# Choosing whom the experts keep: a capacity search over lanes of experts, and one over tiles of experts

## The chip, the cores and the metric

The kernel runs on one core of a Trainium2 chip. Its engines are TensorE (PE, with its weight loads PEld), VectorE (DVE), ScalarE (ACT), GpSimd (POOL) and SyncE (SP), which here only issues transfers. The metric is the device time of one execution in microseconds (us); lower is better.

## The reference

32 images of 3 x 224 x 224 and 32 texts of 128 tokens give 32 batches of 196 + 128 = 324 tokens of 192 numbers, 10,368 tokens in all. A windowed attention block and a switch layer with 8 experts follow:

```python
h = tokens(x); h = concatenate([h, txt], axis=1)
h = h + attention(layernorm(h))              # 12 heads, window of 64
h = h + switch(layernorm(h))

def switch(x):
    xf = x.reshape(-1, D);  N = 10368;  capacity = int(1.25 * N / E)     # 1620
    probs = softmax(xf @ switch_w + switch_b)
    prob_max = max(probs);  routes = argmax(probs)
    # rank of a token among those of its expert, by falling prob_max, ties by token number
    keep = rank < capacity
    y = where(keep, expert[routes](xf), xf)  # w1, exact gelu, w2
    return y * prob_max
```

Which tokens of an expert lie within its capacity is the part that the change deals with.

## The kernel before

The program has two loops and a stretch between them.

**The batches.** `body(i, ...)` of each engine works on three batches at a time: the attention of batch i, the output projection of i-1 and the routing of i-2, with the tokens of the next batch filled in. DVE's `route` and `place` find the expert of each token, its probability and its slot: tokens of an expert lie one behind another in a DRAM buffer XS ("dispatched"), with `CAPR` rows for each expert. POOL's `scatter` (lines 602 to 609) sends the rows (`ROW`: the token, its statistics, its probability, its number) there with three indirect transfers a batch, addressed by `SLI`. In its next `body` `second(a, 0)` of DVE waits for these (`s_scat`) before it writes ROW again. `place` also writes the probabilities, spread by expert, to `PME` (line 1486).

**The stretch between** (DVE lines 1555 to 1618). DVE builds the table of tiles `TBI` on one partition: for each of NT = 88 tiles of 128 tokens its first row in XS and its expert. Then it looks, for all 8 experts at once, for the probability TAUL at which just the capacity is reached: 27 steps of halving (`count_step`), each of which counts with a reduction over 128 partitions (16 lanes an expert) x 768 columns how many probabilities lie above MID; PE adds the lanes of an expert (`blkh`, line 1159), and DVE moves the bounds. 14 further steps over the token numbers of those at the bound (KEY) find IDXL, up to which ties are kept. Two matmuls spread both bounds to all partitions, and LIM holds them.

The keys came by DRAM: at the end of the batches SP stores PME and loads it by lanes (PX). Behind that, in SP's order, stand the loads of the expert weights W1 and W2 (lines 522 to 528), then the padding rows of XS and the first tiles' rows. ACT rounds W1 and W2 to high parts (lines 838 to 841; it waits for W1, for the last row and for all scatters), and POOL subtracts them for the low parts (lines 643 to 645), 16 parts each. W1 lies in the place of the image and projection buffers, W2 in that of the first batch buffers, the high parts of W1 over H, R, XN, V, ROW and others.

**The expert loop.** For each of 88 tiles PE makes both layers (three matmuls for each product of high and low parts), ACT the gelu. DVE's `compare` sets a tile's probabilities and token numbers against its expert's bounds, POOL's `factors` makes from that, in four small operations, the weights c1 (expert) and c2 (the token itself) for `residual_part` and `combine`. PE enters this loop when all 16 low parts are there.

The order of the work is the order of the code on each engine; engines wait for each other by semaphores written by hand.

## Time and profile before

| | us |
|---|---|
| median of 3 runs | 1473.91 |
| lowest and highest | 1467.74, 1475.31 |
| the profiled execution | 1464.26 |
| its span, first to last instruction | 1462.5 |
| PE busy | 1296.4 (89%) |
| DVE busy | 1102.5 (75%) |
| POOL busy | 613.9 (42%) |

The span is what the trace covers. The busy shares are means over stages with different limits, so the stages must be read one by one: the page's slices show where PE stands still, the windows how busy each engine is in a stretch, the timeline what one engine does there, in brackets how long it stood idle before and what ended that.

### The profile page before, as it was taken

What the parts mean: (1) busy time and instruction counts of PE and PEld (TensorE: products, weight loads), DVE (VectorE), ACT (ScalarE), POOL (GpSimd) and SP (SyncE); (2) the same over time, 40 slices, a digit from 0 to 9 for tenths busy, and PEclk for the clock granted to TensorE, in tenths of its full rate; (3) what the DMA queues carried; (4) which work ended last, traced back from release to release, by engine and by line L of the source; (5) the groups of instructions that cost most, each with busy time, mean ns of one, the idle gap of its engine ahead of it and who ended that gap; (6) DMA issues with size and microseconds to landing.
All of it is one profiled execution on the core that took longest, in us unless ns stands there. A gap on an engine that the chain in (4) does not pass through costs nothing.

```text
span 1462.5 us, 48172 instructions
## 1 busy us (share of the span) xinstructions
PE 1296.4 (89%) x15571; PEld 1165.9 (80%) x15572; DVE 1102.5 (75%) x3729; ACT 707.2 (48%) x1306; POOL 613.9 (42%) x1101
## 2 busy tenths in 40 slices
PE   4799999999999999999999997000799999999996
PEld 4678888888888888888888886000799999999996
DVE  6367777777777777777777874788688888888885
ACT  0356556565575665656656553050344444444442
POOL 6214333343333433334333331194355555555554
PEclk9699999999999999999999997555899999999998
DMA  7121222212222122221222210750011111111110
GB/s 180 47 57 51 69 62 66 69 45 73 62 66 67 47 73 62 65 67 49 73 62 62 65 33 27 177 162 0 18 45 44 43 43 42 40 42 43 41 42 29
DMA packets 68639, 88.04 MB, mean 60 GB/s; under 512 B 13024, under 2 KB 58474, under 8 KB 68609
## 3 DMA queue, kind: packets, MB, share of 16 engines
q1 hardware_dynamic: 59778, 71.22, 18.1%
q0 software_dynamic: 8832, 16.45, 3.6%
q8 instruction: 16, 0.26, 0.1%
q14 instruction: 13, 0.11, 0.0%
HBM read 53.17 MB, written 18.44 MB: 49 GB/s over the span
## 4 chain that ended last, share of the span: by engine, by line
PE 77%; DVE 8%; issue 8%; ACT 3%; DVEq 1%; POOL 0%; DMA 0%; POOLq 0%; ACTq 0%
PE HX L1190 13%; PE G L900 10%; PE G L936 6%; PE ST L999 6%; PE YX L1213 6%; PE Y L1013 6%; PE ST L991 4%; PE TX L1201 4%; PE YX L1219 4%; DVE MX L1396 3%; PE ST L958 3%; ACT PR L709 3%; PE G L885 2%; PE G L886 2%; PE ST L966 2%
## 5 line engine op out<-in xcount | busy, mean ns | idle before, releaser
L1396 DVE TENSOR_REDUCE MX<-ST 108x4 f32<-108x468 f32 x288 | 167.3, 635 | 18.2 <-PE ST L966 14.1
L709 ACT ACTIVATE PR<-ST 117x1296 f32<-117x1296 f32 x96 | 120.2, 1253 | 108.3 <-PE ST L999 108.3
L900 PE MATMUL G<-WEH,imgH 121*108 121x194 f32 x512 | 139.8, 273 | 0.3 <-DVE WP L1331 0.3
L866 ACT CAST HTH<-TX 128x384 fp32r<-128x384 f32 x176 | 75.8, 482 | 131.7 <-PE TX L1201 131.7
L900 PE MATMUL G<-WEH,imgL 121*108 121x194 f32 x512 | 133.5, 261 | 0.0
L900 PE MATMUL G<-WEL,imgH 121*108 121x194 f32 x512 | 133.1, 260 | 0.0
L1013 PE MATMUL Y<-V,PR 117*54 117x17 f32 x4608 | 132.7, 203 | 0.5 <-DVE ysb L1414 0.5
L1013 PEld LDWEIGHTS Y<-V,PR 117*54 117x54 f32 x4608 | 123.2, 130 | 11.5 <-issue 0.7
L582 POOL TENSOR_TENSOR gpause<-neghalf 128x1 f32<-128x1 f32 x120 | 23.3, 194 | 256.9 <-DVE TK L1489 156.9
L854 ACT ACTIVATE HS<-HX 128x768 f32<-128x768 f32 x89 | 72.3, 812 | 112.2 <-PE HX L1190 112.2
L617 POOL TENSOR_TENSOR imgL<-img,imgH 121x1568 fp32r<-121x1568 f32 x32 | 113.4, 3545 | 29.7 <-DVE XN L1373 29.6
L607 POOL DMA_INDIRECT dispatched<-ROW,SLI x96 | 98.6, 1027 | 40.9 <-issue 40.9
L1213 PE MATMUL YX<-W2HL,HTH 128*128 x528 | 113.2, 348 | 0.0
L681 POOL DMA_INDIRECT out_dram<-OT,OI x88 | 90.7, 1030 | 51.1 <-issue 51.1
L999 PEld LDWEIGHTS ST<-arena,KT 32*117 32x117 f32 x2304 | 86.7, 177 | 30.8 <-issue 30.8
L1686 DVE TENSOR_TENSOR HTL<-TX,HTH 128x384 fp32r<-128x384 f32 x176 | 89.9, 552 | 22.5 <-ACT HTH L866 21.7
L999 PE MATMUL ST<-arena,KT 32*117 32x108 f32 x2304 | 103.4, 271 | 0.0
L1159 PE MATMUL TX<-CN,blkh 128*128 128x1 f16 x41 | 7.6, 185 | 98.4 <-DVE arena L1592 98.4
L900 PEld LDWEIGHTS G<-WEH,imgH 121*108 121x108 f32 x512 | 91.6, 179 | 2.4 <-DVE WP L1331 0.4
L900 PEld LDWEIGHTS G<-WEL,imgH 121*108 121x108 f32 x512 | 90.9, 178 | 0.0
L900 PEld LDWEIGHTS G<-WEH,imgL 121*108 121x108 f32 x512 | 90.9, 178 | 0.0
L598 POOL TENSOR_TENSOR ve<-ROW,epsc 128x3 f32<-128x3 f32 x32 | 6.2, 195 | 198.6 <-DVE ROW L1436 198.6
(265 smaller groups left out, 3788.4 us busy)
## 6 DMA issues: line engine op xcount, KB each, us to landing
img<-in_x SPq DMA_DIRECT2D x32, 741.1 KB
scratch<-dispatched SPq DMA_DIRECT2D x92, 102.0 KB, 1.9
V<-VT SPq DMA_DIRECT2D x32, 258.2 KB
W<-in_w SPq DMA_DIRECT2D x4, 1152.0 KB
W<-in_w SPq DMA_DIRECT2D x8, 576.0 KB, 9.7
V<-VT SPq DMA_DIRECT2D x32, 129.1 KB
WS<-in_wtok SPq DMA_DIRECT2D x5, 726.0 KB
V<-VT SPq DMA_DIRECT2D x32, 100.4 KB
```

Source lines behind the costliest of these rows:

```text
L607: gp.indirect_dma_start(XS[:, :], bass.IndirectOffsetOnAxis(ap=SLI[0:ROWS[j], j:j + 1], axis=0), ROW[0:ROWS[j], j, :], None, bounds_check= ...
L617: nc.gpsimd.tensor_tensor(cut(imgL[:, :, 0:NPATCH]), img[:, :, :], imgH[:, :, 0:NPATCH], ALU.subtract).then_inc(g_il, 1)
L681: gp.indirect_dma_start(out, bass.IndirectOffsetOnAxis(ap=OI[:, u:u + 1], axis=0), OT[:, u, :], None, bounds_check=N - 1, oob_is_err=False ...
L709: nc.scalar.activation(PR[:, j % 2, :, :, :, :, :].rearrange("p m o g s q -> p m (o g s q)"), ST[0:KW, :, 0:8 * QB], ACT.Exp).then_inc(a_e ...
L900: mm(G[0:HT, 0, PLACE * j:PLACE * j + D + 2], cut(a[:, k, HT * j:HT * j + HT]), cut(w[:, k, :]), start=(k == 0 and a is imgH and w is WEH) ...
L936: last = mm(G[0:HC, (2, 3, 0, 1)[n], 0:T], cut(w[:, c, HC * n:HC * n + HC]), cut(xs[:, :]), start=(m == 0), stop=(m == len(SPLIT) - 1))
L999: last = mm(ST[0:KW, r, place:place + 2 * QB], KT[32 * r:32 * r + 32, g, QB * t:QB * t + KW], QD[32 * r:32 * r + 32, :, g, QB * t:QB * t + ...
L1013: last = mm(Y[64 * s:64 * s + QB, (HD + 1) * h:(HD + 1) * (h + 1)], PR[:, j % 2, h % HG // 2, s, h // HG, h % 2, :], V[:, 2 * j + s, (HD + ...
L1190: last = mm(HX[:, 2 * v + half, 0:FF // 2], cut(x[0:r, v, c, :]), cut(w[0:r, c, bass.ds(e, 1), half * (FF // 2):(half + 1) * (FF // 2)]), ...
L1213: mm(YX[:, 0:2 * D], cut(HTH[:, f, :]), cut(W2HL[:, bass.ds(e, 1), f, :, :].rearrange("p o s d -> p (o s d)")), start=(f == 0), stop=(f == ...
L1396: v.tensor_reduce(M[:, u, :, r, :], ST[0:2 * QB, r, 0:4 * KW].rearrange("p (t g k) -> p t g k", t=2, g=2), AX_X, ALU.max, negate=True).the ...
L1686: v.tensor_tensor(cut(HTL[:, 3 * b:3 * b + 3, :]), TX2[:, b, 0:384].rearrange("p (f n) -> p f n", f=3), HTH[:, 3 * b:3 * b + 3, :], ALU.su ...
```

## The change

**The keys.** `place` no longer fills PME. It writes a pair (probability, token number) into FT, and POOL's new `find` sends these pairs with three more indirect transfers a batch to a buffer of their own, PXS ("found"), by the same slots as the rows; a batch's finds stand behind its scatters, for the last batch ahead of them. `place` waits for the finds of the batch before (`s_find`). PXS is zeroed at the start from R by three transfers of SP, for which ACT waits (`s_zero`). At the end POOL gathers PXS by tiles: partition k holds the 128 pairs of tile k (PT, 88 x 256). POOL's finds, scatters and the gather:

```python
def find(a):
    for j in range(3):
        gp.indirect_dma_start(PXS[:, :], IndirectOffsetOnAxis(ap=SLI[0:ROWS[j], j:j + 1], axis=0),
                              FT[0:ROWS[j], j, :], None, ...).then_inc(s_find, 16)
```

**The search.** The 27 steps stay, on 88 partitions x 128 columns; PE's matrix `same` adds the tiles of one expert. The 14 index steps go. Instead, a running sum (scan) over the ties of a tile and a matmul with `lower` for the tiles before place each tie, and GT holds for every token its weights: probability if kept, and the rest. Two transposes turn them so that tile k's weights are column k of GATE.

**The expert loop.** `fetch` copies a tile's column of GATE to c12; `compare` and `factors` go.

**The table** is built with a tile on each partition (columns of 8) and turned by two matmuls.

**The weights.** W1 is loaded behind the last projection (`p_qkv`), W2 behind the last output projection (`p_proj`). ACT makes two of W1's high parts before the exponentials of the last batch; DVE subtracts the first four low parts ahead of the search, POOL the other twelve behind the gather. PE enters the expert loop after W1's parts, and waits for W2's at the first second layer.

```diff
@@ sync
+            for at in range(0, words, 3 * D):
+                sp.dma_start(flat[:, at:at + n], R[...][:, 0:n]).then_inc(s_zero, 16)
             load_txt(0)
...
-            sp.wait_ge(d_row, NB)
-            sp.dma_start(PD.rearrange("e p g -> p e g"), PME[:, :, :]).then_inc(s_pd, 16)
-            sp.dma_start(TX, numbers).then_inc(s_px, 16)
-            sp.wait_ge(s_pd, 16)
-            sp.dma_start(PX, PD.rearrange("e (a b) g -> (e a) (b g)", b=SPAN)).then_inc(s_px, 16)
+            sp.wait_ge(p_qkv, 6 * NB)
             (loads of W1)
+            sp.wait_ge(p_proj, 3 * NB)
             (loads of W2)
@@ gpsimd
-            for n, (high, low, weights) in enumerate(parts):
-                gp.wait_ge(a_split, n + 1)
+            gp.wait_ge(d_idx, 1)
+            gp.wait_ge(s_find, 48 * NB)
+            gp.wait_ge(g_r2, NB)
+            nc.gpsimd.tensor_tensor(ve2[:, :], epsc[:, :], epsc[:, :], ALU.add).then_inc(g_hold, 1)
+            gp.indirect_dma_start(PT, None, PXS.rearrange("(k n) w -> k (n w)", n=128), ...).then_inc(s_px, 16)
+            for n, (high, low, weights) in enumerate(parts[DVE_PARTS:]):
+                gp.wait_ge(a_split, DVE_PARTS + n + 1)
                 nc.gpsimd.tensor_tensor(cut(low), weights, high, ALU.subtract).then_inc(g_split, 1)
...
-                nc.gpsimd.tensor_copy(lim[:, u:u + 1, :], LIM[:, bass.ds(e, 1), :])
+                nc.gpsimd.tensor_copy(c12[:, u:u + 1, :], GATE[:, bass.ds(k, 1), :])
-                    factors(k + 1, (u + 1) % 4)
@@ scalar
             body(NB, False, True, True, False, False)
+            act.wait_ge(s_exp, 16 * EXP_LOADS)
+            act.wait_ge(s_set, 16 * SET_LOADS)
+            act.wait_ge(p_pv, 3 * NB)
+            act.wait_ge(d_h2, 3 * NB)
+            for high, _, weights in parts[0:EARLY_PARTS]:
+                copy(cut(high), weights).then_inc(a_split, 1)
             body(NB + 1, False, False, True, False, False)
...
             act.wait_ge(d_row, NB)
-            act.wait_ge(s_scat, 48 * NB)
             for n, (high, _, weights) in enumerate(parts):
+                if n < EARLY_PARTS:
+                    continue
+                if n == 5:
+                    act.wait_ge(s_scat, 48 * NB)
@@ vector, place
+                if not (isinstance(a, int) and a == 0):
+                    dve.wait_ge(s_find, 48 * a)
+                link(v.reciprocal(FT[:, :, 0], ES[:, :]))
...
-                v.tensor_tensor(PME[...], OH[:, :, :], wide(ROW[:, :, DX + 2]), ALU.mult)
+                v.tensor_copy(FT[:, :, 1], TK[:, :])
@@ vector, behind the table
+            for n, (high, low, weights) in enumerate(parts[0:DVE_PARTS]):
+                dve.wait_ge(a_split, n + 1)
+                v.tensor_tensor(cut(low), weights, high, ALU.subtract).then_inc(d_split, 1)
@@ vector, search (88 partitions in place of 128, 128 columns in place of 768)
-            dve.wait_ge(s_px, 32)
+            dve.wait_ge(s_px, 16)
             with dve.Fori(0, TAU_STEPS // 9) as n:
...
-            v.tensor_scalar(GE, PX, TAUL[:, 0:1], -float(SKIP) - 1.0, ALU.is_gt, ALU.mult)
-            link(v.scalar_tensor_tensor(KEY, PX, TAUL[:, 0:1], TX, ALU.is_equal, ALU.mult))
-            link(v.scalar_tensor_tensor(KEY, KEY, float(SKIP), GE, ALU.add, ALU.add))
-            with dve.Fori(0, IDX_STEPS // 7) as n:
-                for m in range(7):
-                    count_step(n * 7 + (TAU_STEPS + m), KEY, ALU.is_lt, ALU.is_le, IDXL)
+            v.tensor_scalar(GE, PX, TAUL[0:NT, 0:1], 0.0, ALU.is_gt, ALU.add, accum_out=CN[0:NT, :])
+            v.tensor_scalar(EQT, PX, TAUL[0:NT, 0:1], 0.0, ALU.is_equal, ALU.add, accum_out=TIES).then_inc(d_cn, 1)
+            link(v.tensor_tensor_scan(KEY, ones[0:NT, :], EQT, 0.0, ALU.mult, ALU.add))
+            dve.wait_ge(p_cnt, TAU_STEPS + 1)
+            link(v.tensor_scalar(INC[0:NT, :], TX2[0:NT, 0, 0:1], -1.0, float(CAP), ALU.mult, ALU.add))
+            link(v.tensor_tensor(INC[0:NT, :], INC[0:NT, :], TX2[0:NT, 0, 1:2], ALU.subtract))
+            link(v.scalar_tensor_tensor(KEY, KEY, INC[0:NT, 0:1], EQT, ALU.is_le, ALU.mult))
+            link(v.tensor_tensor(KEY, KEY, GE, ALU.add))
+            link(v.tensor_tensor(GT[:, 0, :], KEY, PX, ALU.mult))
+            v.tensor_tensor(GT[:, 1, :], PX, GT[:, 0, :], ALU.subtract).then_inc(d_key, 1)
+            dve.wait_ge(p_gate, 1)
+            v.tensor_copy(GATE[:, 0:NT, :], ...).then_inc(d_lim, 1)
```

POOL between the last batch's rows (L582 is `hold`) and the expert weights, before (the number behind a name is the shape that is written):

```order
L598 TENSOR_TENSOR ve<-ROW,epsc 128x3
L600 TENSOR_TENSOR ROW<-ve,neghalf 128x3
L582 TENSOR_TENSOR gpause<-neghalf 128x1
L607 DMA dispatched<-ROW,SLI 84096x204 x3
L645 TENSOR_TENSOR W1L<-W,W1H 96x1536 x4
L645 TENSOR_TENSOR W1L<-W,W1H 97x1536 x4
L645 TENSOR_TENSOR W2HL<-W,W2HL 128x6x192 x8
```

POOL in the same place now, with L608 the finds and L661 the gather:

```order
L602 TENSOR_TENSOR ve<-ROW,epsc 128x3
L604 TENSOR_TENSOR ROW<-ve,neghalf 128x3
L586 TENSOR_TENSOR gpause<-neghalf 128x1
L608 DMA found<-FT,SLI 84096x2 x3
L619 DMA dispatched<-ROW,SLI 84096x204 x3
L660 TENSOR_TENSOR ve<-epsc 128x3
L661 DMA arena<-found,GI 88x256
L667 TENSOR_TENSOR W1L<-W,W1H 97x1536 x4
L667 TENSOR_TENSOR W2HL<-W,W2HL 128x6x192 x8
```

The finds stand ahead of the last scatters, the gather behind them, and POOL's first subtraction, twelve in place of sixteen, behind all of it.

DVE from the last batch's slots to the first reduction of the search, before:

```order
L1485 CAST SLI<-SLF 128x3
L1486 TENSOR_TENSOR PME<-OH,ROW 128x3x8
L1488 COPY ROW<-TK 128x3
L1489 TENSOR_SCALAR TK<-TK 128x3
L1556 TENSOR_SCALAR NTE<-BASE 128x8
...
L1564 TENSOR_TENSOR AE<-AE,cst 1x8
L1571 TENSOR_TENSOR arena<-cst,FE 1x736
L1572 TENSOR_TENSOR arena<-cst,FI 1x736
L1573 TENSOR_TENSOR arena<-arena 1x736
...
L1580 CAST TBI<-TBF 1x184
L1585 MEMSET TAUL 128x1
...
L1592 TENSOR_SCALAR arena,CN<-arena,MID 128x768
```

DVE in the same place now (L1610 are the low parts):

```order
L1508 CAST SLI<-SLF 128x3
L1509 COPY FT<-TK 128x3
L1510 COPY ROW<-TK 128x3
L1511 TENSOR_SCALAR TK<-TK 128x3
L1578 TENSOR_SCALAR NTE<-BASE 128x8
...
L1594 TENSOR_REDUCE arena<-arena 92x1
L1595 TENSOR_REDUCE arena<-arena 92x1
...
L1601 TENSOR_SCALAR TBI<-TX 1x184
L1603 TENSOR_SCALAR same<-TX,arena 88x88
...
L1610 TENSOR_TENSOR W1L<-W,W1H 96x1536 x4
L1613 MEMSET TAUL 128x1
...
L1620 TENSOR_SCALAR arena,CN<-arena,MID 88x128
```

The eight wide operations on one partition are gone, four low parts of W1 stand ahead of the search, and a reduction has 128 columns.

ACT at the end of the batches, before:

```order
L709 ACTIVATE PR<-ST 117x1296 x3
L718 COPY YT<-G 96x108 x2
L718 COPY YT<-ST 96x108 x4
L781 ACTIVATE EL<-LS 128x24 x2
L841 CAST W1H<-W 96x1536 x4
L841 CAST W1H<-W 97x1536 x4
L841 CAST W2HL<-W 128x6x192 x8
```

Its rows up to the last attention are the same now, and then:

```order
L714 ACTIVATE PR<-ST 117x1296 x3
L723 COPY YT<-G 96x108 x2
L723 COPY YT<-ST 96x108 x4
L786 ACTIVATE EL<-LS 128x24
L842 CAST W1H<-W 96x1536 x2
L786 ACTIVATE EL<-LS 128x24
L853 CAST W1H<-W 96x1536 x2
L853 CAST W1H<-W 97x1536 x4
L853 CAST W2HL<-W 128x6x192 x8
```

Two of W1's high parts moved ahead of the last exponentials (EL).

## Rows read from the trace of the kernel before

**Rows 1.** The page, PE's busy tenths in 40 slices of the span

```profile
PE   4799999999999999999999997000799999999996
```

**Rows 2.** Windows over the whole program: busy time and instructions of each engine

```profile
core 0: us, PE busy (x) PEld busy (x) DVE busy (x) ACT busy (x) POOL busy (x), PEclk, DMA share, GB/s
60.00:909.00 849.00, 832.62 (x12506) 715.22 (x12507) 633.64 (x2284) 506.07 (x924) 302.41 (x340) 0.99 0.22 60
...
934.00:988.00 54.00, 5.00 (x27) 2.79 (x27) 43.77 (x162) 19.61 (x16) 34.89 (x12) 0.50 0.69 185
...
1053.00:1440.00 387.00, 387.00 (x2652) 382.81 (x2651) 318.14 (x996) 159.63 (x331) 209.32 (x663) 1.00 0.14 42
```

**Rows 3.** Timeline, DVE, one search step: start, duration, line, operation, out, in

```profile
959.91 1.01 DVE L1592 TENSOR_SCALAR_CACHE_REDUCE arena<-arena,MID 128x768 f32<-128x768 f32 x1
...
961.90 1.01 DVE L1592 TENSOR_SCALAR_CACHE_REDUCE arena<-arena,MID 128x768 f32<-128x768 f32 x1
```

**Rows 4.** Timeline, DVE, from the end of the 27 steps to LIM

```profile
988.30 5.28 DVE L1607 TENSOR_SCALAR arena<-arena,TAUL 128x768 f32<-128x768 f32 x1 [0.21 <-DVE TAUL L1597]
...
1000.36 1.01 DVE L1592 TENSOR_SCALAR_CACHE_REDUCE arena<-arena,MID 128x768 f32<-128x768 f32 x1 [0.22 <-DVE arena L1612]
...
1030.06 0.17 DVE L1618 COPY LIM<-TX 128x16 f32<-128x16 f32 x1 [1.11 <-PE TX L1164]
```

**Rows 5.** Timeline, DVE, from the last row's slot to the first search step

```profile
923.50 0.17 DVE L1489 TENSOR_SCALAR TK<-TK 128x3 f32<-128x3 f32 x1
...
925.19 0.16 DVE L1564 TENSOR_TENSOR AE<-AE,cst 1x8 f32<-1x8 f32 x1
925.38 0.91 DVE L1571 TENSOR_TENSOR arena<-cst,FE 1x736 f32<-1x736 f32 x1
...
933.67 1.01 DVE L1592 TENSOR_SCALAR_CACHE_REDUCE arena<-arena,MID 128x768 f32<-128x768 f32 x1 [0.23 <-DVE MID L1587]
```

**Rows 6.** Timeline, POOL: one pass of the batches, then the last scatters and weights

```profile
788.62 0.20 POOL L598 TENSOR_TENSOR ve<-ROW,epsc 128x3 f32<-128x3 f32 x1 [5.98 <-DVE ROW L1436]
...
791.01 0.70 POOL L587 TENSOR_TENSOR trstd<-tvar,neghalf 108x2 f32<-108x2 f32 x1 [1.22 <-DVE tvar L1343]
...
924.57 1.05 POOL L607 DMA_INDIRECT dispatched<-ROW,SLI  x1 [0.64 <-issue]
...
927.46 1.48 POOL L607 DMA_INDIRECT dispatched<-ROW,SLI  x1 [0.30 <-issue]
953.11 27.18 POOL L645 TENSOR_TENSOR W1L<-W,W1H 96x1536 fp32r<-96x1536 f32 x8 [24.18 <-ACT W1H L841]
980.25 22.36 POOL L645 TENSOR_TENSOR W2HL<-W,W2HL 128x1152 fp32r<-128x1152 f32 x8
```

**Rows 7.** Timeline, SP and ACT: the weights' transfers, the last exponentials, W1's high parts

```profile
895.88 0.78 SPq L490 DMA_DIRECT2D MM<-mT  x1
...
928.08 2.35 SPq L524 DMA_DIRECT2D W<-in_w  x4
...
920.50 0.22 ACT L781 ACTIVATE EL<-LS 128x24 f32<-128x24 f32 x1 [13.32 <-DVE LS L1460]
951.56 11.09 ACT L841 CAST W1H<-W 96x1536 fp32r<-96x1536 f32 x8 [30.83 <-DMA W<-in_b]
```

**Rows 8.** Landings of the scatters' tile, issues from 0 to 900, then 895 to 950

```profile
DMA to landing us min/median/max: 2.5/2.6/3.3
...
DMA to landing us min/median/max: 2.6/3.1/8.5
```

**Rows 9.** Timeline, DVE: the wait for a scatter near the end of the batches

```profile
916.18 0.91 DVE L1426 TENSOR_TENSOR ROW<-G,R 108x200 f32<-108x200 f32 x3 [6.22 <-DMA dispatched<-ROW,SLI]
```

**Rows 10.** Timeline, the start of the program: DVE and ACT

```profile
41.70 1.76 DVE L1316 TENSOR_TENSOR WEL<-WE,WEH 121x1552 fp32r<-121x1552 f32 x1
...
38.57 0.51 ACT L816 CAST WAH<-WA 128x384 fp32r<-128x384 f32 x1 [4.02 <-DMA B<-in_b]
...
44.72 1.51 ACT L695 ACTIVATE sq<-img 121x1568 f32<-121x1568 f32 x1 [3.31 <-issue]
```

More of the change, by code:

```diff
@@ L272, in build @@
         ROW = batch("ROW", [128, 3, RW])
-        PME = batch("PME", [128, EXPERTS, TILES])
+        utrib = batch("utrib", [128, 128], BF16)
         batch_turn.close()
@@ L609, in scatter @@
                                           oob_is_err=False).then_inc(s_scat, 16)
+                if not last_one:
+                    find(a)
             def image_low(i):
@@ L618, in image_low, with body @@
                                         ALU.subtract).then_inc(g_il, 1)
-            def body(i, back, do_route, more, more2):
+            def body(i, back, do_route, more, more2, last_one=False):
                 if do_route:
-                    scatter(i - 2)
+                    scatter(i - 2, last_one)
                 if back:
@@ L1206, in layer2 @@
                 e = pe.value_load(TBI[0:1, 1, bass.ds(k, 1)], min_val=0, max_val=EXPERTS - 1)
-                if not (isinstance(k, int) and k == 0):
+                if isinstance(k, int) and k == 0:
+                    pe.wait_ge(g_split, len(parts) - DVE_PARTS)
+                else:
                     pe.wait_ge(d_out, k)
@@ new lines, in _ @@
+            v.tensor_scalar(GI[0:NT, :], COL[0:NT, 0:1], 1.0 / 128, None, ALU.mult).then_inc(d_idx, 1)
+            dve.wait_ge(p_col, 1)
+            v.tensor_scalar(TBI[0:1, :, :], TX2[0:1, 1, 0:256].rearrange("p (w n) -> p w n", w=2)[:, :, 0:NTP],
+                            1.0, None, ALU.mult).then_inc(d_tab, 1)
+            v.tensor_scalar(same[0:NT, 0:NT], TX2[0:NT, 1, 128:128 + NT], COL[0:NT, 1:2], None, ALU.is_equal)
+            link(v.tensor_scalar(lower, TX2[0:NT, 1, 128:128 + NT], COL[0:NT, 1:2], None, ALU.is_equal))
```

193 lines of the change are left out of this document (94 added, 99 removed).

## Prediction

> **What bounds the kernel now.** I read the page's slices first. PE stands at 8 or 9 tenths nearly throughout, except for a hole of about four slices of 36.6 us [rows 1]. The windows then say what each stretch hangs on [rows 2]. From 60 to 909 us PE is busy for 832.6 of 849 us, and from 1053 to 1440 for all of 387: these two stages last as long as PE's work lasts, whatever other engines save. In the hole between them, from 934 to 988, PE is busy for 5.0 of 54 us and DVE for 43.8. There one DVE chain sets the pace, with a short matmul as an answer in each step. The expert loop needs the result of that chain (LIM at 1030.06, [rows 4]), so a microsecond taken out of the chain is a microsecond of the span. The question is only how long the new chain is, and when it can begin.
>
> **The search itself.** One step lasts 1.99 us from reduction to reduction, 1.01 of it the reduction over 768 columns [rows 3]. A DVE operation on 8 columns takes 0.16 us and one on 736 takes 0.91 [rows 5], so a column costs 0.75 / 728 = 1.03 ns. The new reduction has 128 columns, 640 fewer: 0.66 us less, a step of 1.33 us. The first 27 steps lasted from 933.67 to 988.30 (54.6 us with the two turns of the loop); now 54.6 - 27 x 0.66 = 36.8 us. The three full-width operations that build KEY (988.30 to 1000.36, 12.1 us) and the 14 index steps with the broadcast (1000.36 to 1030.06, 29.7 us) go altogether [rows 4].
>
> What replaces them has no row: two reductions, a scan, four operations of 128 columns, four small ones, and two answers of PE. I take 0.16 + 128 x 1.03 ns = 0.29 us for each of eight operations, and for each answer the part of a step that isn't its reduction, 0.98 us: 8 x 0.29 + 2 x 0.98 = 4.3 us. The lower end is 3 us, if the chain overlaps as the small operations of a step do. The upper end is 18 us, if each of the five operations with two SBUF inputs waits for one of POOL's subtractions of 2.8 us [rows 6], and I keep it for the first rival. Search and end: 36.8 + 4.3 = 41.1 us, where 933.67 to 1030.06 was 96.4.
>
> **When it begins.** I count from the moment t at which the last batch's rows are placed (before: 923.67, the end of the first row of [rows 5]).
> DVE: the table took from there to 933.67, 10.0 us, eight operations of 736 columns on one partition. The new table is about 22 operations of 8 to 88 columns; some 17 wait for the one ahead (0.2 us from start to start) and there is one answer of PE (0.98 us), so 4.5 us, and 5.5 with the two 88-column matrices. Behind it DVE now makes four low parts of 1536 columns. The start of the program shows one of 1552 columns in 1.76 us while POOL stood still [rows 10]: 4 x 1.76 = 7.0. DVE is ready at t + 12.5, and at most one POOL subtraction of 3.4 us later.
> POOL: from t to its first issue takes 0.9 us, and issues follow each other every (927.46 - 924.57) / 2 = 1.45 us [rows 6]. There are now six, finds first: t + 9.6. Then it waits for the finds to land, issues the gather (about 1.5 us with a small operation ahead), and the gather lands. An indirect transfer landed in 2.6 us (the median) in the calm part of the program and in up to 8.5 near the weight loads [rows 8]: t + 13.7 to t + 19.6. I take t + 16, nearer to the calm value, because the loads of W2 should be almost through by then.
>
> **How t moves.** The W1 loads no longer wait for the last row. They go out behind SP's last transfer of the batches at 895.88 instead of at 928.08, and by the 23.5 us that they took (until ACT began at 951.56) they land at about 920 [rows 7]. Three things sit beside them that had quiet queues before. DVE waited 6.2 us for the scatter of the last batch but one and went on at 916.18 [rows 9]; by the two landing times of [rows 8] that comes 0 to 5.9 us later. ACT must make two W1 copies (11.09 / 8 = 1.4 us each) after the loads and before the exponentials that it did at 920.50 [rows 7]: 0 to 2.6 us, and not added to the first, because these copies also wait for what that scatter releases. And the last row now waits for the finds of the batch before, 3 issues of 1.3 us later than its scatter: 0 to 2 us. I take 4 us together, bounds 0 to 7: t = 927.7.
>
> The search begins at 927.7 + 16 = 943.7, and GATE is there at 943.7 + 41.1 = 984.8, where LIM ended at 1030.2: **45.4 us** out of the chain.
>
> **What lies beside other work.** In each of 30 passes POOL issues three finds more, about 3 x 1.3 = 3.9 us; its idle time ahead of the next operation there was 5.98 us [rows 6], so 2 us of cover remain. DVE gets one more reciprocal of 3 columns, and a copy in place of a product, some 0.05 us a pass; whether that reaches PE no row shows, so I book 1 us in all (0 to 3). The three comparisons on DVE and the four products on POOL for each of 88 tiles go, and give nothing, since PE is busy for 387 of 387 us there [rows 2]. The new zero writes (0.67 MB) queue behind the set-up loads, which ended at 38.57; ACT needs them at 44.72, so 6 us cover the 3.4 that 0.67 MB take at the rate of W1 (4.6 MB in 23.5 us) [rows 7, 10]. The split of the weights stays hidden if POOL ends in time: twelve subtractions from about t + 12, 4 x 3.4 + 8 x 2.8 = 36 us [rows 6], so t + 48 = 976, some 9 us ahead of GATE and further ahead of the first second layer. If that cover were gone, each late subtraction would cost its 2.8 us. On POOL they stand behind the wait for the finds and the gather, which is why they begin no earlier; on SP the padding rows and the first tiles stand behind the weights as before, and nobody needs them ahead of GATE.
>
> **The sum.** The profiled span 1462.5 - 45.4 + 1 = 1418.1 us, and with the 1.8 us around it 1419.9 against its own 1464.26. The median of the runs shown is 9.6 us above that execution; on its level the forecast is 1473.91 - 44.4 = 1429.5, and I say 1429. With every bound at its good end (t unmoved, begin at t + 13.7, an end of 3 us, passes unchanged) the saving is 45.4 + 4 + 2.3 + 1.3 = 53; at the bad ends (t + 7, begin 3.6 us later, two blocked operations of 2.8 in the end, 3 us in the passes) it is 45.4 - 3 - 3.6 - 5.6 - 3 = 30. The first on the level of the profiled execution and the second on that of the median: 1411 to 1444.
>
> **Rivals.**
> 1. *DVE and POOL block each other.* POOL subtracts while DVE makes its low parts and perhaps the end of the search. For it: at 988.30, with POOL in its W2 subtractions, 768 columns took 5.28 us [rows 4], where the column rate gives 0.95. Against it: the reductions take 1.01 us beside POOL's W1 subtractions [rows 3, 6], and POOL should be through before the end. Price: four parts that each wait 3.4 us and five operations that each wait 2.8 are 28 us, leaving 17 (time 1457); half of that gives 1443. Chance 0.13. The Trainium skill (SBUF — State Buffer, Who interferes with whom) says that a DVE instruction with two SBUF inputs, or a tensor_scalar in a two-port mode, and a GpSimd instruction that reads SBUF exclude each other, the second waiting for the first to end, and that the form that also writes an accumulator stays out of this; the 5.28 us of a tensor_scalar and the steady 1.01 us agree with it.
> 2. *The pairs arrive late.* The finds' rows land slowly behind W2, and the gather behind them: both at 8.5 us, 10 us more, 1439. For it: DVE's wait at 916.18; against: six transfers of the kind needed 3.1 us in the median even there [rows 8]. Chance 0.12. The Trainium skill (DMA: Bandwidth & Descriptors, Specifications) asks for transfers of at least 512 B, smaller ones being done by read-modify-write; a find writes 8 B a row, and no run here shows such rows.
> 3. *The finds break the batch loop, and the kernel is slower.* POOL's idle 5.98 us, and 1.22 us more ahead of the power for the next batch's tokens [rows 6], hold 7.2 us; three finds fill that from 2.4 us apiece, issue gap included. From there each tenth of a microsecond costs 0.3 us in each of 30 passes, since the next batch's normalisation, for which PE waits, comes later: at 3.0 us a find 30 x 1.8 = 54 us, more than the gain: 1483. Against it: the last scatters of 816 B rows, beside the weight loads, took POOL 1.05 to 1.48 us [rows 6]. Chance 0.04.
> 4. *The gain isn't there*, because POOL's twelve subtractions, or W2, become what the expert loop waits for. They would have to end some 30 us later than worked out: 1465 to 1475. Chance 0.03.
>
> **Chances.** The forecast 0.68; rivals 0.13, 0.12, 0.04 and 0.03. The range for 8 times in 10 runs from 1411 (all good ends, on the level of the profiled execution) to 1446 (takes in the second rival and half of the first). A measurement of this kernel tells about 0.5% (7 us) from no change: faster 0.94, the same 0.02, slower 0.04.
>
> **What would show it.** In the timeline after: reductions of 88x128 about 1.33 us apart, 27 of them, beginning near 944; an end of 4 to 5 us; W1 landed by about 920 and the last row near 928; POOL's last subtraction near 976; PE's busy share in the loop stretches unchanged, with passes of the same length. It is wrong if the steps keep near 2 us, if low parts on DVE take well over 2 us each, if the first reduction stands after 955, or if the passes have grown.

## The result, and the profile of the changed kernel

| | before | changed |
|---|---|---|
| median of 4 runs | 1474.61 | 1449.85 |
| lowest and highest | 1467.74, 1478.58 | 1441.67, 1454.05 |
| the profiled execution | 1464.26 | 1448.23 |
| its span | 1462.5 | 1446.4 |

The ratio is 0.984, with a 95% interval of 0.9808 to 0.9871. The kernel became faster, as forecast, but by 1.6%: 25 us at the median (16 between the profiled executions) where 45 were forecast, and 1449.85 lies above the range of 1411 to 1446.

The span splits at three moments: the first and the last placing of a batch (DVE's last operation on TK), and the end of the bounds (LIM before, GATE now). All instructions that touch TK, one group a row, the times of the first and the last start behind the durations; first the kernel before, then the changed one:

```profile
L1489 DVE TENSOR_SCALAR TK<-TK x32: 168/168/170, 122.4 to 923.5; 128x3 f32<-128x3 f32 x32
```

```profile
L1511 DVE TENSOR_SCALAR TK<-TK x32: 168/168/171, 123.4 to 951.9; 128x3 f32<-128x3 f32 x32
```

| stretch | before | changed | difference |
|---|---|---|---|
| to the first placing | 122.4 | 123.4 | +1.0 |
| first to last placing | 801.1 | 828.5 | +27.4 |
| last placing to the end of the bounds | 106.7 | 57.2 | -49.5 |
| from there to the end of the span | 432.3 | 437.3 | +5.0 |

LIM ended at 1030.23 [rows 4]. The changed kernel's DVE, from the wait for the gather to GATE (timeline; in brackets the idle time before and what ended it):

```profile
957.32 1.74 DVE L1610 TENSOR_TENSOR W1L<-W,W1H 96x1536 fp32r<-96x1536 f32 x1
...
967.61 0.34 DVE L1620 TENSOR_SCALAR_CACHE_REDUCE arena<-arena,MID 88x128 f32<-88x128 f32 x1 [3.52 <-DMA arena<-found,GI]
...
985.60 0.34 DVE L1620 TENSOR_SCALAR_CACHE_REDUCE arena<-arena,MID 88x128 f32<-88x128 f32 x1
986.95 0.34 DVE L1620 TENSOR_SCALAR_CACHE_REDUCE arena<-arena,MID 88x128 f32<-88x128 f32 x1
...
1005.11 0.34 DVE L1635 TENSOR_SCALAR_CACHE_REDUCE arena<-arena,TAUL 88x128 f32<-88x128 f32 x1 [0.22 <-DVE TAUL L1625]
...
1008.75 0.34 DVE L1647 COPY GATE<-TX 128x176 f32<-128x176 f32 x1 [0.65 <-PE TX L1183]
```

So the stretch behind the last placing did what was forecast, and most of the missing gain went in the batch loop. PE's row of the page hardly shows it (nines, as in [rows 1]), but the row of its clock does: three eights among the nines of the loop (a fourth, the 26th digit, is its end).

```profile
PE   5699999999999999999999999601999999999996
...
PEclk9699999899999899899999999855899999999998
```

Windows around the first two of three such places (us, then busy time and instructions of PE, PEld, DVE, ACT, POOL; the granted clock, DMA share, GB/s):

```profile
256.00:270.60 14.60, 13.38 (x171) 11.27 (x171) 11.08 (x35) 5.17 (x8) 7.79 (x9) 1.00 0.34 66
270.80:284.20 13.40, 13.40 (x171) 11.99 (x168) 6.15 (x28) 6.23 (x11) 4.74 (x4) 0.50 0.11 26
284.50:489.00 204.50, 200.28 (x2966) 172.02 (x2966) 154.45 (x565) 120.79 (x220) 97.59 (x108) 1.00 0.27 63
489.30:502.70 13.40, 13.40 (x174) 11.99 (x171) 6.14 (x28) 6.19 (x11) 4.74 (x4) 0.50 0.09 23
```

For 13.65 us TensorE runs at 1.2 in place of 2.4 GHz, in three passes (from 601.8 a third time). Those passes last 33.0 to 33.7 us, between placings at 255.07 and 288.08, for instance; about two thirds of the others last 26.2 to 26.3. V holds the attention's values, MM takes a row of maxima, and H the next batch's texts; SP sends all three (V<-VT, MM<-mT, H<-in_txt). Ahead of the first two stretches PE waited for V, 1.05 and 1.72 us. Ahead of the third it waited 0.32 us for V and then 1.26 us for MM, and the clock fell within that second wait (at 601.8, the wait ended at 602.54). PE's waits for transfers in the loop and DVE's for the texts, in total, number and longest, then the first of the three passes on POOL, SP and PE, and PE's row of the third:

```profile
PE Y L1025 <- DMA V<-VT: 4.9, 6, 1.7
PE ST L1003 <- DMA MM<-mT: 1.6, 2, 1.3
...
DVE BN L1379 <- DMA H<-in_txt: 6.4, 8, 2.0
```

```profile
260.12 0.98 POOL L608 DMA_INDIRECT found<-FT,SLI  x1 [0.30 <-issue]
...
262.02 0.85 SPq L508 DMA_DIRECT2D V<-VT  x1
...
270.09 1.89 PE L1025 MATMUL Y<-V,PR 117*54 117x17 f32 x48 [1.05 <-DMA V<-VT]
...
602.54 0.94 PE L1003 MATMUL ST<-MM,identx 118*117 118x432 bf16 x2 [1.26 <-DMA MM<-mT]
```

SP issues V on time, 6.95 us behind the placing at 255.07 (6.97 in the kernel before), and the finds are issued around it, at 260.12, 261.41 and 262.72. In the kernel before, PE never waited for V or MM in the loop, nor DVE for the texts.

The traces also record each packet of a transfer. V goes in packets of 816 bytes, the texts in packets of 768. Of these, 21,982 between 100 and 870 us in the changed kernel, 198 took over 0.6 us, the longest 3.06; there are some in each of the 28 passes, 11 to 14 us behind the placing. In the kernel before none took over 0.30 us. So the delay is there in every pass, and the six waits for V and two for MM are what shows of it on PE.

### The profile page after: what moved, and what is told of

Same layout as the page of the kernel before. It is cut to its first block and busy times, and to the rows that moved or that the text cites. A ratio compares the mean times of both kernels' runs of the same rounds, so it can differ in the third digit from the quotient of the medians.

```text
span 1446.4 us, 47134 instructions
## 1 busy us (share of the span) xinstructions
PE 1317.0 (91%) x15562; PEld 1185.8 (82%) x15563; DVE 1022.5 (71%) x3422; ACT 707.7 (49%) x1306; POOL 623.1 (43%) x838
## 5 line engine op out<-in xcount | busy, mean ns | idle before, releaser
L1025 PE MATMUL Y<-V,PR 117*54 117x17 f32 x4608 | 139.9, 207 | 5.4 <-DMA V<-VT 4.9
L1025 PEld LDWEIGHTS Y<-V,PR 117*54 117x54 f32 x4608 | 130.3, 136 | 17.5 <-DMA V<-VT 6.0
L1011 PEld LDWEIGHTS ST<-arena,KT 32*117 32x117 f32 x2304 | 89.0, 181 | 31.7 <-issue 31.7
L608 POOL DMA_INDIRECT found<-FT,SLI x96 | 95.8, 998 | 29.6 <-issue 29.6
L1233 PEld LDWEIGHTS YX<-W2HL,HTH 128*128 128x128 f32 x528 | 88.7, 188 | 0.0
```

The costliest lines, as they stand in the source:

```text
L608: gp.indirect_dma_start(PXS[:, :], bass.IndirectOffsetOnAxis(ap=SLI[0:ROWS[j], j:j + 1], axis=0), FT[0:ROWS[j], j, :], None, bounds_check= ...
L1011: last = mm(ST[0:KW, r, place:place + 2 * QB], KT[32 * r:32 * r + 32, g, QB * t:QB * t + KW], QD[32 * r:32 * r + 32, :, g, QB * t:QB * t + ...
L1025: last = mm(Y[64 * s:64 * s + QB, (HD + 1) * h:(HD + 1) * (h + 1)], PR[:, j % 2, h % HG // 2, s, h // HG, h % 2, :], V[:, 2 * j + s, (HD + ...
L1233: mm(YX[:, 0:2 * D], cut(HTH[:, f, :]), cut(W2HL[:, bass.ds(e, 1), f, :, :].rearrange("p o s d -> p (o s d)")), start=(f == 0), stop=(f == ...
```

## The experiments

### What the finds cost: leaving them out

In the kernel's POOL part, `scatter`, and DVE's wait for the finds with them:

```diff
-                if not last_one:
-                    find(a)
 place, DVE:
-                if not (isinstance(a, int) and a == 0):
-                    dve.wait_ge(s_find, 48 * a)
```

> The finds of the first 31 batches are left out (only the last batch's pairs are sent, so the search sees a thirty-second of them). In the trace of the changed kernel the passes without a disturbance last 26.24 us, but PE waits for the V<-VT transfers in six of them, and three stretches of 13.65 us at a granted clock of one half follow. Theory A, the finds' landings get in the way of V<-VT and of the text loads: no wait of PE for V<-VT, no half-clock stretch between 80 and 880 us, the last batch placed near 927 instead of 952, the time about 25 us under the changed kernel's profiled 1448, so near 1423. Theory B, the passes grow from something else of the change (a longer start, the reciprocal and the copy on DVE): the last batch still near 950, the time within 5 us of 1448. Theory C, the half-clock stretches are chance and belong to the chip: they are there as well.

1423.11 us (1421.04 to 1424.23), ratio 0.9671 (0.9623 to 0.9719). PE does not wait for V, no packet of V or of the texts took over 0.44 us, and a window over the loop has the full clock:

```profile
80.00:880.00 800.00, 793.65 (x12051) 684.04 (x12052) 610.31 (x2237) 484.59 (x883) 293.60 (x330) 1.00 0.23 61
```

From the first to the last placing it takes 805.5 us, 4.4 more than the kernel before, all of it in the last two passes:

```profile
L1507 DVE TENSOR_SCALAR TK<-TK x32: 169/169/171, 123.4 to 928.9; 128x3 f32<-128x3 f32 x32
```

B and C fall: the finds are the cause. Whether it is their landing, as theory A has it, or POOL's three issues, this run can't tell; the next three can. Of the 26.7 us between the medians of this kernel and the changed one, the loop holds 23 in the traces (805.5 against 828.5).

### Which property of the finds does it

Three kernels keep the three transfers and their place, and change the rows, in a DRAM buffer of their own (PXW): 512 bytes; 8 bytes, 512 bytes apart; 64 bytes, one behind another. The rows of 512 and of 64 bytes are constants.

```diff
-    gp.indirect_dma_start(PXS[:, :], IndirectOffsetOnAxis(ap=SLI[...]), FT[0:ROWS[j], j, :], ...)
+    512: gp.indirect_dma_start(PXW[:, :], IndirectOffsetOnAxis(ap=SLI[...]), cst[0:ROWS[j], 0:128], ...)
+    8 apart: gp.indirect_dma_start(PXW[:, :], IndirectOffsetOnAxis(ap=SLW[...]), FT[0:ROWS[j], j, :], ...)
+             (DVE: v.tensor_scalar(SLW, SLF, 64.0, None, ALU.mult); PXW has rows of 2 words)
+    64: gp.indirect_dma_start(PXW[:, :], IndirectOffsetOnAxis(ap=SLI[...]), cst[0:ROWS[j], 0:16], ...)
```

> Each find sends 512 bytes of constants a row to a buffer of its own with 512-byte rows, in place of the pair's 8 bytes; the count of transfers, their place in POOL's order and the slots are the same (the search sees zeros). Theory A1, it is the 8-byte writes that hold the DMA engines: V<-VT lands no later than some 13 us after the rows of the pass are placed (without finds 12.05), PE does not wait for it, no half-clock stretch in the loop, the time near 1425. Theory A2, any three more transfers of 108 rows between the scatter and V<-VT do it, by their number or their bytes (0.17 MB more in a pass): V<-VT lands at 13 to 16 us as now or later, PE waits in as many passes or more, 1445 to 1460. Theory B2, it is POOL's time for three more issues: passes as in the changed kernel.

> The finds keep their place in POOL's order and their 8 bytes a row, but each row lands 512 bytes from the next (the slots times 64, one small DVE operation more; the search sees zeros). If the size of a write holds the DMA engines, PE waits for V<-VT in several passes as in the changed kernel (six there) with half-clock stretches, 1440 to 1455. If it is that 8-byte rows of neighbouring slots lie close together and are written at the same time, it is like the kernel with 512-byte rows: no wait, 1423 to 1428.

> The finds send 64 bytes of constants a row to a buffer of 64-byte rows, one behind another (the search sees zeros). If only the size counts and all rows under 512 bytes are alike, as slow as 8-byte rows: waits for V<-VT, 1440 to 1455. If closeness counts, or a size that 64 bytes reach, near 1425.

| rows | median | ratio (interval) | PE's waits for V |
|---|---|---|---|
| 8 bytes, close (the change) | 1449.85 | 0.984 (0.9808 to 0.9871) | 6 |
| 512 bytes | 1425.86 | 0.9694 (0.9619 to 0.977) | none |
| 8 bytes, 512 apart | 1429.09 | 0.9729 (0.9672 to 0.9786) | none |
| 64 bytes, close | 1424.94 | 0.9673 (0.9626 to 0.9719) | none |

Each entry of the last column is from one trace; none of these three has a half-clock stretch between the first placing and 880 us. (The trace with 64-byte rows has one from 79 to 100 us, ahead of the first placing and so of any find.) The whole list of PE's waits in the loop with 8-byte rows 512 bytes apart is one row, of another kind, as short as in the kernel before:

```profile
PE Y L995 <- DVE MX L1418: 4.5, 28, 0.2
```

SP's queue between 100 and 880 us, in the changed kernel and then with the 8-byte rows 512 bytes apart (packets, MB, share of 16 engines' time), shows the same: less was moved in the first, and it took more time.

```profile
q1 hardware_dynamic: 29535, 39.25, 21.9%
```

```profile
q1 hardware_dynamic: 30402, 39.86, 19.2%
```

In none of the three did a packet of V or of the texts take over 0.39 us, although the finds were under way at the same time of the pass (with the 8-byte rows apart from 6.7 to 9.8 us behind the placing, in the changed kernel from 6.7 to 10.0, medians over the passes). So it is neither POOL's three issues nor the size of a row: 8-byte rows delay nothing when they lie apart. It is 8-byte rows of neighbouring slots, many of which are written at the same time. The buffer is another one too, and no run has close 8-byte rows in it; that this matters is not ruled out. The Trainium skill (DMA: Bandwidth & Descriptors, Specifications) gives 512 bytes as the least transfer for full rate and says that below it the DMA does a read-modify-write. Here 64-byte rows and lone 8-byte rows, both far below it, cause no such delay, so that size doesn't tell this harm. How the chip orders writes to neighbouring slots, no run shows.

### Where the finds could stand

Three places in POOL's pass were tried: behind the statistics and ahead of the image's low part; in two gaps (one find behind the second normalisation, two behind `trstd`); and as the last work of the pass, with FT and SLI doubled.

```diff
 body, POOL (late):
                 if more:
                     front(i + 1)
+                if do_route and not last_one:
+                    find(i - 2)
                 if more2:
                     image_low(i + 2)
 split:
+                    find(i - 2, (0,) if more else (0, 1, 2))    ahead of front
 front:
                 nc.gpsimd.tensor_tensor(trstd[...], tvar[...], neghalf[...], ALU.pow).then_inc(g_trstd, 1)
+                if found is not None:
+                    find(found, (1, 2))
 after the image (FT, SLI with one more dimension; w: 0 for even batches, 1 for odd ones):
                 if more2:
                     image_low(i + 2)
+                if do_route and not last_one:
+                    find(i - 2, w)
 place, DVE:
-                    dve.wait_ge(s_find, 48 * a)
+                    dve.wait_ge(s_find, 48 * (a - 1))
```

> The finds of a batch are issued behind POOL's work on the next batch's statistics, ahead of its subtraction of the image's low part, so some 13 us later in the pass; nothing else is changed. Theory A, the finds hurt only because they land while V<-VT and the text loads are under way: passes of 26.2 us throughout, no wait of PE for V<-VT, no half-clock stretch, the last batch placed near 927, about 1423. Rival, POOL's three issues are too much for a pass wherever they stand: the low part of the image or the next wait for the finds becomes late, and the passes stay above 26.8 us on average, 1440 or more.

1595.81 us, ratio 1.0834 (1.0776 to 1.0893): the theory's number falls, though V was not delayed (no packet over 0.42 us). Of the rival the bound holds, and the image's low part did come late, but what that cost is not POOL's time: it is a collision with DVE. One pass on DVE, POOL and PE:

```profile
208.73 3.98 DVE L1475 TENSOR_TENSOR LG<-ROW 128x24 f32<-128x24 f32 x1
```

```profile
209.12 3.54 POOL L629 TENSOR_TENSOR imgL<-img,imgH 121x1568 fp32r<-121x1568 f32 x1
```

```profile
214.56 0.17 PE L1060 MATMUL Y<-OHb,utrib 108*128 108x8 bf16 x1 [3.00 <-DVE OHb L1489]
```

The finds moved POOL's subtraction by some 3 us, on top of DVE's first product of the routing, which then took 3.98 us instead of 0.18 and ended with the subtraction. PE stood 3 us in 24 passes up to 900 us, the clock fell in most passes, and passes lasted 29 to 35 us. The Trainium skill (SBUF — State Buffer, Who interferes with whom) says that a DVE instruction with two SBUF inputs and a GpSimd instruction that reads SBUF exclude each other; the trace agrees, as the product takes both of its inputs from ROW.

> The finds stay 8 bytes a row, but each stands in a gap of POOL's: the first one behind the power for the second normalisation, the other two behind the power for the next batch's tokens, where POOL waits 2.9 us for DVE. Nothing of POOL's later work moves by more than 0.3 us. They are issued from about 12 us behind the placing of the rows, when V<-VT has landed. Theory: the 8-byte rows hurt only what is under way when they land. Then the passes last 26.2 to 26.3 us throughout, PE does not wait for V<-VT, no half-clock stretch in the loop, POOL's subtraction of the image's low part stays clear of DVE's routing products (0.18 us each, not 3.98 as with the finds moved behind the statistics), and the time is that of the kernel without finds, 1423 to 1427. Rival: 8-byte rows cost wherever they land, or the shifted statistics come late to DVE: passes above 26.8 us on average, 1440 or more.

1459.69 us, ratio 0.9922 (0.9896 to 0.9948), slower than the changed kernel. PE no longer waits for V, but in its place, in nearly every pass, for the next batch's tokens:

```profile
PE G L934 <- DVE XN L1396: 13.7, 28, 0.7
```

```profile
355.45 1.19 POOL L610 DMA_INDIRECT found<-FT,SLI  x1 [0.23 <-issue]
356.94 0.99 POOL L610 DMA_INDIRECT found<-FT,SLI  x1 [0.30 <-issue]
357.96 0.20 POOL L596 TENSOR_TENSOR ve<-MV,epsc 128x3 f32<-128x3 f32 x1
358.24 0.88 POOL L598 TENSOR_TENSOR rstd<-ve,neghalf 128x3 f32<-128x3 f32 x1
```

POOL's `ve` now starts without a gap before it: the two finds filled that gap and more. The passes grew to 26.8 us, 17 us over the loop, with a few half-clock stretches on top. The last pass took 25.7 us, in the changed kernel 19.0, for in it DVE waited for the finds of the batch before, which POOL issued only at 948.57 to 951.21:

```profile
957.84 0.18 DVE L1501 RECIPROCAL FT<-ES 128x3 f32<-128x3 f32 x1 [7.28 <-DMA found<-FT,SLI]
```

The second half of this run's rival holds, and with it what the third rival of the prediction named: the next batch's normalisation comes later. Its first half does not, as no packet of V or of the texts took over 0.28 us. The expected shift of 0.3 us was too small.

> FT and SLI exist twice, by even and odd batches, so that a batch's finds may land a pass later; POOL issues them as the last work of its pass, behind the subtraction of the image's low part, in the gap in which it waited 3 to 4 us for the next placing. Nothing that POOL does for the next batch's statistics moves (with the finds in the gap ahead of them the passes were 26.80 us, as DVE waited for rstd). The 8-byte rows land around the next placing, ahead of V<-VT. Theory: what the finds cost is only what they collide with, so passes of 26.2 to 26.3 us, no wait of PE for V<-VT or for DVE XN, and 1423 to 1428. Rival: they now collide with what is under way there, the scatters' rows and the first two MM<-mT transfers: PE waits for MM<-mT, half-clock stretches follow, 1435 or more.

1426.34 us, ratio 0.9711 (0.967 to 0.9752). No wait for V, for MM or for XN; the window from 80 to 880 has clock 1.00, and from the first to the last placing 805.6 us pass:

```profile
L1512 DVE TENSOR_SCALAR TK<-TK x32: 169/169/172, 121.5 to 927.1; 128x3 f32<-128x3 f32 x32
```

```profile
248.25 1.05 POOL L608 DMA_INDIRECT found<-FT,SLI  x1 [0.22 <-issue]
```

No packet of V or of the texts took over 0.27 us. Close 8-byte rows therefore cost only where they delay what PE is about to need.

### Behind the last placing

The gather ahead of the last scatters, on top of the split finds:

```diff
 scatter, POOL:
                 if last_one:
                     find(a)
+                    gather()
                 for j in range(3):
```

> As the kernel with the finds in POOL's gaps, and for the last batch the gather of the pairs goes out ahead of the last three scatters instead of behind them. In the changed kernel the last scatter's issue ended 961.6, the gather was issued at 962.67 and the search began at 968.1, with DVE waiting for it since 962.4. If the search waits for the gather's place in POOL's order, the search begins 2 to 4 us earlier in relation to the last placing (16.1 us behind it before, 12 to 14 now) and the time falls by as much. If the finds' own landing is what the gather waits for, nothing changes.

1457.27 us, ratio 0.9889 (0.9845 to 0.9934). DVE's search began 13.7 us behind the placing (973.03, with 1.66 us of waiting for the gather) in place of 15.5 (975.08, 3.46): 1.8 us, just under what was expected; the rest is the landing of the finds, for which POOL itself now waits. The time alone can't tell 1.8 us.

And the first tile's first layer under the search (POOL's part between the low parts of W1 and W2; on DVE the first `low_parts` stands behind the eighteenth step):

```diff
 POOL:
+                        nc.gpsimd.tensor_tensor(XM[:, k, :], RT[:, k, 0:D], RT[:, k, DX:DX + 1].broadcast_to([128, D]), ALU.subtract)
+                        nc.gpsimd.tensor_tensor(XM[:, k, :], XM[:, k, :], RT[:, k, DX + 1:DX + 2].broadcast_to([128, D]), ALU.mult)
 PE:
+            with pe.Fori(0, third) as n:
+                step(n)
+            turn(0, 0)
+            with pe.Fori(third, 2 * third) as n:
+                step(n)
+            turn(1, 1)
+            ahead = layer1_parts(0, 0)
+            for n in range(2 * third, TAU_STEPS):
+                step(n)
+                next(ahead)
...
```

> As the kernel before it, and the first tile's first layer (statistics of the first three tiles' rows applied on POOL between the low parts of W1 and those of W2, their transposes, twelve matmuls, the gelu) is done while the search runs, one or two matmuls behind each of the last nine counts of PE. In the changed kernel GATE was there at 1009.1 and the first tile's output at 1025.2, 16.1 us later; the second layer alone needs the hidden layer's transposes, their copies and 12 matmuls, some 6 to 8 us. If the chain behind GATE sets the pace, 7 to 9 us less than the kernel before it; if PE's matmuls among the counts slow the search by about as much (a count behind two matmuls of 0.4 us at the low clock), or POOL's later low parts of W2 (6 small operations ahead of them) become what the second layer waits for, less than 3.

1458.72 us, ratio 0.9887 (0.9844 to 0.993), so no gain in time over the kernel before it (1457.27). The first tile's output came 3.2 us earlier in relation to the placing, not the 7 to 9 of the expectation's first branch. From GATE to the first output it took 8 us in place of 16, but the search took 5.5 us longer, and PE's row shows that the matmuls among the counts were the lesser part of that:

```profile
989.20 0.64 PE L1195 MATMUL TX<-cst,XM 128*96 128x128 f32 x2 [6.28 <-POOL XM L680]
```

The transpose stood too early and blocked the counts until POOL had made XM. In the next kernel it stands behind the eighteenth count, the finds are behind the image's low part, and the 192 bytes of the question below are left free:

```diff
-            with pe.Fori(0, third) as n:
+            with pe.Fori(0, 2 * third) as n:
                 step(n)
             turn(0, 0)
-            with pe.Fori(third, 2 * third) as n:
+            for n in range(2 * third, 2 * third + 3):
                 step(n)
             turn(1, 1)
```

> The kernel with the finds behind the image's low part, and with the gather ahead of the last scatters (measured: the search begins 1.8 us earlier), the 192 bytes left free, and the first tile's first layer under the search, now with its first transpose behind the eighteenth step (it waited 5.3 us for POOL when it stood behind the ninth) and two matmuls behind each of the last six counts. If the finds cost nothing there: 1.8 + 3 (tile period) + 7 to 8 us under the kernel with the moved finds alone, so near 1412. If the counts are slowed or the second layer waits for POOL, some 4 us more.

1420.59 us, ratio 0.9668 (0.9624 to 0.9713). The first tile's output is 63.4 us behind the placing, 11 less than in the kernel with the moved finds alone (74.3):

```profile
990.04 0.34 DVE L1700 COPY GATE<-TX 128x176 f32<-128x176 f32 x1 [0.31 <-PE TX L1280]
...
998.11 0.41 DVE L1731 SCALAR_TENSOR_TENSOR OT<-YX,c,scratch 128x192 f32<-128x192 f32 x1
```

About 6 us were gained instead of 12 to 13, since in the profiled executions the last batch was placed 7.5 us later (934.6 against 927.1): 2.8 at the start, 4.6 in the last pass but one, which takes 27 or 32 us as the clock falls there, in the kernel before too (27.0 and 31.7 in its two traces). In both kernels DVE waited 10.2 to 10.3 us for the scatters of the last batch but one. Which weights hold them?

```diff
 SP (W2 behind):
             sp.wait_ge(p_proj, 3 * NB)
+            sp.wait_ge(s_scat, 48 * (NB - 1))
 SP (W1 behind):
             sp.wait_ge(p_qkv, 6 * NB)
+            sp.wait_ge(s_scat, 48 * (NB - 1))
```

> As the last kernel, with one wait more: SP issues W2 only when the scatters of the last batch but one have landed. In the last kernel DVE waited 10.16 us for them (6.22 in the kernel before, where no weights were under way), and SP's eight W2 loads went out from 919.2, in the same microseconds as those three scatters (918.0 to 921.5). If W2's bytes hold the scatters' rows back, DVE's wait falls to 4 to 7 us and the last batch is placed 3 to 6 us earlier, while W2, needed only some 20 us behind the placing, costs nothing: 3 to 6 us less. If W1, issued at 898.7 and under way until some 23 us later, is what holds them, the wait stays above 9 us.

> As the kernel with the first layer under the search, but SP issues W1 (and W2 behind it) only when the scatters of the last batch but one have landed. With W1 under way DVE waited 10.2 to 11.5 us for those scatters, with W2 alone held back still 10.20, in the first trace of the kernel before, with no weights under way, 6.22. If W1's bytes hold the rows back, the wait falls to 6 to 7 us. The price should be seen as well: W1 lands some 20 us later, ACT's first two high parts and the last exponentials behind them with it, so the last batch is placed later by about 15 us and the time is 10 to 20 us over the last kernels' 1417 to 1421. If the wait stays at 10 us, it isn't the weights.

With W2 held back 1416.98 us (1412.06 to 1424.35), ratio 0.9604 (0.9561 to 0.9647); with W1 held back, and W2 behind it, 1436.33 in one execution. DVE's wait with W2 held back, then with W1:

```profile
930.61 0.91 DVE L1482 TENSOR_TENSOR ROW<-G,R 108x200 f32<-108x200 f32 x3 [10.20 <-DMA dispatched<-ROW,SLI]
```

```profile
920.61 0.91 DVE L1482 TENSOR_TENSOR ROW<-G,R 108x200 f32<-108x200 f32 x3 [6.17 <-DMA dispatched<-ROW,SLI]
```

W2 is not the cause and W1 is: without it under way the wait is that of the kernel before [rows 9], in one trace. Early W1 costs 4 to 5 us here and is well worth it, for with W1 late DVE waited 22.4 us for the last exponentials. The kernel with W2 held back is the fastest that ran; its difference to the one without that wait is within their spread, so this wait has not been shown to help.

### Two smaller questions

```diff
+        sb("spacer", [128, 48])
```

> 192 bytes a partition are left free, so that the expert loop's operands (weights, XMTH, HTH, HTL and the rest) lie at the addresses that they had in the kernel before; nothing else is changed. The tiles of the expert loop last 4.710 us in the changed kernel and 4.673 before, with the same matmuls. If the addresses of the operands do it, 4.673 again, and 3.2 us less in all; if it is the instructions' own place, or what the other engines do meanwhile, 4.710.

1438.98 us in one execution (two half-clock stretches in the loop, against three). The tile period, from the first to the last output (87 periods), is back at (1425.7 - 1019.1) / 87 = 4.673 us; in the changed kernel it was (1434.9 - 1025.2) / 87 = 4.71:

```profile
L1679 DVE SCALAR_TENSOR_TENSOR OT<-YX,c,scratch x88: 405/407/408, 1019.1 to 1425.7; 128x192 f32<-128x192 f32 x88
```

The expectation held, but the kernel without finds, at the addresses of the changed one, also had 4.667. So the addresses are not shown to be the cause, and what is stays open.

> The kernel before once more, for a second trace of it. Its runs spread from 1462 to 1482 us, and the profiled one of the first trace (1464.3) lies at the low end, with no half-clock stretch in the batch loop. If half-clock stretches come in the batch loop of other executions without any finds, there are some here and the time is 7 us higher for each; if not, the loop is as in the first trace and the spread comes from the stretch between the loops.

1472.69 us, and no half-clock stretch in the batch loop here either. The span is 8.4 us longer than in the first trace: 4.6 in the last pass but one, 3.8 in the building of KEY, 1.5 up to the first output, and 1.4 less at the start. One operation stands out; in [rows 4] it took 5.28, and the two behind it 3.35 and 3.22, in place of 1.01 and 0.95 here:

```profile
991.41 13.72 DVE L1607 TENSOR_SCALAR arena<-arena,TAUL 128x768 f32<-128x768 f32 x1 [0.21 <-DVE TAUL L1597]
```

It ended at 1005.13, 0.4 us behind POOL's last subtraction of W2: here DVE's first operation stood through all that POOL had left.

## Why the prediction failed, step by step

**The search: right.** A step lasts 1.35 us (forecast 1.33), the 27 steps 37.5 from the first reduction to the end's first row (36.8), the end 4.0 (4.3). The first rival did not come, DVE and POOL did not block each other there: POOL's last subtraction ended 47.2 us behind the last placing (forecast 48), ahead of the end of the search.

**When it begins: right from the last placing on.** Low parts of 1.74 us (1.76), through 12.0 us behind the placing (12.5), the first reduction 15.6 behind it (16). The second rival did not come.

**How t moves: right in size.** The last two passes grew by 2.6 us (4 forecast, 0 to 7), and DVE's wait for the scatters from 6.22 to 11.53, inside its bounds; in a later kernel W1 is shown to be its cause.

**What lies beside other work: wrong, and this is the step that failed.** I booked 1 us (0 to 3) for the batch loop and it was 24.8 up to the last two passes: three stretches at the low clock (7 us each) and shorter waits. Two signs that the prediction named came with it: longer passes, and a first reduction after 955 (967.6). I counted the finds as POOL's time, three issues against 5.98 us of idle time, and that count was good: undisturbed passes grew by 0.02 us. I did not follow the transfers themselves to the queue that they share. SP's V<-VT goes out 6.95 us behind the placing, between the finds, and the texts and MM behind it; in my text they don't occur. Third rival, right place, wrong mechanism: I looked for the harm in POOL's order, and found it there only in the kernels that moved the finds. The 512-byte rule stood in my second rival, where I applied it to the last batch's finds and the gather alone. The Trainium skill (DMA: Bandwidth & Descriptors, Issuing engines are not separate DMA queues) has the sentence that I should have weighed: transfers that different engines start run on the same 16 DMA engines and interleave. The waits for V, MM and the texts behind POOL's finds agree with it.

**The expert loop: 0 booked, 5.0 measured.** 3.2 are the longer tile period (cause open). Another 1.6 lie ahead of the first output, which came 16.1 us behind GATE, where it was 14.4 behind LIM: the clock came back 11.4 us after PE began there, in place of 6.5. In the second trace of the kernel before these were 15.9 and 11.2, so that part is not shown to be the change's. The start cost 1.0 more; I had booked none.

The sum of the trace: 1.0 + 24.8 + 2.6 - 49.5 + 5.0 = -16.1. Without the loop's loss the forecast held: the kernel without finds took 1423 us and the one with the finds moved 1426, where I forecast 1429 for finds that cost 1 us. The last microseconds of that agreement prove little, since I also carried the 9.6 us between the first trace and the median over to the changed kernel, and 3.8 of the 8.4 that the second trace has more lie in the building of KEY, which the change removes.

## What to carry to other kernels

A transfer that is added to a loop is more than its issue: list which other transfers are under way when it lands, who waits for those, and with how little slack; a wait of some microsecond on TensorE made three passes here seven microseconds longer, by way of the clock. Rows of a few bytes for neighbouring addresses belong into the moment of a pass at which no transfer that the bottleneck is about to need is under way, or must be spread or widened. Before POOL's work is moved by a few microseconds, look for the two-input operation of DVE that it will then meet, and for the gap that it fills.

## What the hardware showed unexpectedly

- Beside close 8-byte rows written to DRAM, single packets of 768 and 816 bytes on another queue took up to 3.06 us; beside such rows 512 bytes apart, or rows of 64 or 512 bytes, at most 0.39.
- After PE had stood for 1.05 and for 1.72 us, the granted clock was 0.50 for 13.65 us, though PE was busy for 13.40 of 13.40 us in it; a third such stretch began within a wait of 1.26 us. After another wait of 0.89 us the clock did not fall. Without finds there was no such stretch inside the loop.
- A DVE product of 24 columns took 3.98 us beside a POOL subtraction (0.18 undisturbed), and one tensor_scalar of 768 columns 13.72 beside several.
- The same matmuls on the same shapes lasted 4.667 to 4.710 us a tile in different builds.
